# Routing of a mixture of experts: one-hots of four choices in one instruction, from half-precision tables

### What does this kernel compute?

```python
def ffn(x):                       # 2048 tokens, 16 experts, 4 choices each
    logits = x @ router_weight.T + router_bias
    top_val, top_idx = jax.lax.top_k(logits, 4)
    scores = zeros_like(logits).at[arange(T)[:, None], top_idx].set(softmax(top_val))
    gate_up = einsum('th,ehd->etd', x, gate_up_proj) + gate_up_proj_bias[:, None, :]
    gate, up = minimum(gate_up[..., ::2], 7.0), clip(gate_up[..., 1::2], -7.0, 7.0)
    hidden = (up + 1.0) * gate * sigmoid(gate * 1.702)
    out = einsum('etd,edh->eth', hidden, down_proj) + down_proj_bias[:, None, :]
    return (out * scores.T[:, :, None]).sum(axis=0)

x = x + 0.5 * ffn(layernorm(x))
x = x + attn(layernorm(x))
x = x + 0.5 * ffn(layernorm(x))
```

### Which lines change?

The loop over 64 single choices becomes a loop over 16 groups of tokens. One instruction compares the slots of a group's four choices with a table, one its four tile numbers, and one multiplies the tile one-hots by the token's number. The choice is the innermost index of the one-hots, of the tables `iota4` and `iotae`, which GpSimd fills at the start, and of `jf` and `sf`; all of these, and the one-hot over experts `hot`, are in half precision. TensorE reads each choice's one-hots with a step of four elements, and its four matmuls of a group signal once. The ring of one-hots holds 3 groups where it held 8 choices. The expert numbers of the tiles are made within the loop, the sum over choices is taken from the accumulator without a copy, and the sums of the weights come behind `sidx`. GpSimd no longer makes tile one-hots.

```diff
-BATCH2_AT = 6
-GRAMS_AT = 8
-SUMS_AT = GRAMS_AT + GRAMS // 4
-LO_EVERY = 4
+BATCH2_AT = 2
+GRAMS_AT = 2
+SUMS_AT = GRAMS_AT + GRAMS // 16
...
+        iota4 = sb("iota4", [P, P, TOP_K], F16)
+        iotae = sb("iotae", [P, EXPERTS, NT], F16)
...
-        topif = wk_area(256, NT, TOP_K)
-        hot = wk_area(512, TOP_K, EXPERTS, NT)
-        hot2 = wk_area(1536, 2, EXPERTS * NT)
+        topif = wk_area(256, TOP_K * NT // 2).bitcast(F16).rearrange("p (k i) -> p k i", k=TOP_K)
+        hot = wk_area(512, TOP_K * EXPERTS * NT // 2).bitcast(F16).rearrange("p (k e i) -> p k e i", k=TOP_K, e=EXPERTS)
+        hot2 = wk_area(1536, EXPERTS * NT).bitcast(F16).rearrange("p (h n) -> p h n", h=2)
...
-        jf = wk_area(3904, TOP_K * NT)
-        sf = wk_area(3968, TOP_K * NT)
+        jf = wk_area(3904, TOP_K * NT // 2).bitcast(F16).rearrange("p (i k) -> p i k", k=TOP_K)
+        sf = wk_area(3968, TOP_K * NT // 2).bitcast(F16).rearrange("p (i k) -> p i k", k=TOP_K)
...
-        codes = wk_area(4244, TOP_K, TILES)
+        codes = wk_area(4244, TOP_K - 1, TILES)
...
-        RING = 8
-        slot_hot = wk_area(4804, RING * P // 2).bitcast(F16).rearrange("p (r s) -> p r s", r=RING)
-        tile_hot = wk_area(4804 + RING * P // 2, RING * TILES // 2).bitcast(F16).rearrange("p (r s) -> p r s", r=RING)
+        RING = 3
+        slot_hot = wk_area(4804, RING * TOP_K * P // 2).bitcast(F16).rearrange("p (r s k) -> p r s k", r=RING, k=TOP_K)
+        tile_hot = wk_area(1024, RING * TOP_K * TILES // 2).bitcast(F16).rearrange("p (r j k) -> p r j k", r=RING, k=TOP_K)
...
+            pool.wait_ge(const_in, 32)
+            nc.gpsimd.tensor_copy(iota4[:, :, :], iota16.unsqueeze(2).to_broadcast([P, P, TOP_K])).then_inc(iotas_set, 1)
+            nc.gpsimd.tensor_copy(iotae[:, :, :],
+                                  const("iota").unsqueeze(2).to_broadcast([P, EXPERTS, NT])).then_inc(iotas_set, 1)
...
-            def tile_hots(s):
-
-                pool.wait_ge(const_in, 32)
-                pool.wait_ge(s["hot"], 1)
-                for n in range(2, TOP_K * NT, 3):
-                    if n >= RING:
-                        pool.wait_ge(s["place_ps"], n - RING + 1)
-                    nc.gpsimd.tensor_scalar(tile_hot[:, n % RING, :], iota16[:, 0:TILES], jf[:, n:n + 1],
-                                            const("tid1")[:, n % NT:n % NT + 1], ALU.is_equal,
-                                            ALU.mult).then_inc(s["tile_hot_pool"], 1)
...
-                for n in range(TOP_K * NT):
-                    if first and GRAMS_AT <= n < SUMS_AT:
-                        for k in range(4 * (n - GRAMS_AT), 4 * (n - GRAMS_AT) + 4):
+                for i in range(NT):
+                    if first and GRAMS_AT <= i < SUMS_AT:
+                        for k in range(16 * (i - GRAMS_AT), 16 * (i - GRAMS_AT) + 16):
                             gram(3, k)
...
-                    k, i = divmod(n, NT)
-                    nc.tensor.matmul(bank[7][:, k * TILES:(k + 1) * TILES], slot_hot[:, n % RING, :],
-                                     tile_hot[:, n % RING, :], start=(i == 0),
-                                     stop=(i == NT - 1)).then_inc(s["place_ps"], 1)
+                    pe.wait_ge(s["slot_hot"], i + 1)
+                    pe.wait_ge(s["tile_hot"], i + 1)
+                    for k in range(TOP_K):
+                        mm = nc.tensor.matmul(bank[7][:, k * TILES:(k + 1) * TILES], slot_hot[:, i % RING, :, k],
+                                              tile_hot[:, i % RING, :, k], start=(i == 0 and k == 0),
+                                              stop=(i == NT - 1 and k == TOP_K - 1))
+                    mm.then_inc(s["place_ps"], 1)
...
+                dve.wait_ge(iotas_set, 2)
                 step(V.tensor_tensor(hot[:, :, :, :],
-                                     const("iota").unsqueeze(1).unsqueeze(3)
-                                     .to_broadcast([P, TOP_K, EXPERTS, NT]),
-                                     topif.rearrange("p i k -> p k i").unsqueeze(2)
-                                     .to_broadcast([P, TOP_K, EXPERTS, NT]), ALU.is_equal))
+                                     iotae[:, :, :].unsqueeze(1).to_broadcast([P, TOP_K, EXPERTS, NT]),
+                                     topif[:, :, :].unsqueeze(2).to_broadcast([P, TOP_K, EXPERTS, NT]), ALU.is_equal))
...
+                def one_hots(i):
+                    if i >= RING:
+                        dve.wait_ge(s["place_ps"], i - RING + 1)
+                    tiles = tile_hot[:, i % RING]
+                    equal = step(V.tensor_tensor(tiles, iota4[:, 0:TILES, :],
+                                                 jf[:, i, :].unsqueeze(1).to_broadcast([P, TILES, TOP_K]), ALU.is_equal))
+                    V.tensor_tensor(slot_hot[:, i % RING], iota4[:, :, :],
+                                    sf[:, i, :].unsqueeze(1).to_broadcast([P, P, TOP_K]), ALU.is_equal).then_inc(s["slot_hot"], 1)
+                    settled(equal)
+                    tiles = tiles.rearrange("p j k -> p (j k)")
+                    V.tensor_scalar(tiles, tiles, const("tid1")[:, i:i + 1], None, ALU.mult).then_inc(s["tile_hot"], 1)
+
+                for i in range(NT):
+                    if first and i == BATCH2_AT:
                         scales(2)
-                    if first and n == SUMS_AT:
+                    if first and i == SUMS_AT:
                         scales(3)
                         make_table()
-                    if first and n % LO_EVERY == STEP_E and n // LO_EVERY + STEP_E < EXPERTS:
-                        weights_lo(n // LO_EVERY + STEP_E)
-                    if n >= RING:
-                        dve.wait_ge(s["place_ps"], n - RING + 1)
-                    if first or n % 3 != 2:
-                        V.tensor_scalar(tile_hot[:, n % RING, :], iota16[:, 0:TILES], jf[:, n:n + 1],
-                                        const("tid1")[:, n % NT:n % NT + 1], ALU.is_equal,
-                                        ALU.mult).then_inc(s["tile_hot"], 1)
-                    V.tensor_scalar(slot_hot[:, n % RING, :], iota16, sf[:, n:n + 1], None,
-                                    ALU.is_equal).then_inc(s["slot_hot"], 1)
+                    if first and i + STEP_E < EXPERTS:
+                        weights_lo(i + STEP_E)
+                    one_hots(i)
+                    if i == BATCH2_AT:
+                        expert_numbers(s)
+
+                dve.wait_ge(s["place_ps"], NT)
+                place = bank[7][:, 0:TOP_K * TILES].rearrange("p (k j) -> p k j", k=TOP_K)
+                step(V.tensor_reduce(csum, place.rearrange("p k j -> p j k"), AX_X, ALU.add))
+                settled()
+                V.tensor_scalar(gidx[:, :], csum, -1.0, 0.0, ALU.add, ALU.max).then_inc(s["gidx"], 1)
...
                 dve.wait_ge(s["wexp"], 1)
                 step(V.tensor_reduce(wsum, wk[:, :, :], AX_X, ALU.add))
...
-                dve.wait_ge(s["place_ps"], TOP_K * NT)
-                step(V.tensor_copy(codes[:, :, :], bank[7][:, 0:TOP_K * TILES].rearrange("p (k j) -> p k j", k=TOP_K)))
-                settled()
-                step(V.tensor_reduce(csum, codes.rearrange("p k j -> p j k"), AX_X, ALU.add))
```

More of the change, by code:

```diff
@@ L198, in macaron_kernel @@
         ecol = wk_area(4240, 1)
-        wsum = wk_area(448, NT)
-        wrec = wk_area(464, NT)
-        codes = wk_area(4244, TOP_K, TILES)
+        wsum = wk_area(4488, NT)
+        wrec = wk_area(4504, NT)
+        codes = wk_area(4244, TOP_K - 1, TILES)
         csum = wk_area(4564, TILES)
@@ L264, in macaron_kernel @@
         w_loaded = [sem(f"w_loaded{b}") for b in range(NG)]
-        table_set, bias_split, bias_stored, bias_rows, ones_set = map(
-            sem, ("table_set", "bias_split", "bias_stored", "bias_rows", "ones_set"))
+        table_set, bias_split, bias_stored, bias_rows, ones_set, iotas_set = map(
+            sem, ("table_set", "bias_split", "bias_stored", "bias_rows", "ones_set", "iotas_set"))
         w_grams, w_diag, w_sums, w_scales, w_hi, w_lo = map(
@@ L280, in macaron_kernel @@
                "etile gidx sidx xhi xlo tcols gu_ps up prod sig hid ht_ps hid_hi hid_lo y_ps y")
-        ffn = [signals(f"ffn{f}", FFN + (" combined", " combined tile_hot_pool")[f], xn_stored=2, gathered=UNROLL, xturned=UNROLL, scattered=UNROLL,
+        ffn = [signals(f"ffn{f}", FFN + " combined", xn_stored=2, gathered=UNROLL, xturned=UNROLL, scattered=UNROLL,
                        y_back=(YC, YL)[f])
@@ L408, in _ @@
                     rows_lo(s)
-                    tile_hots(s)
                 else:
@@ L1022, in routing @@
                 settled()
-                step(V.tensor_copy(topif[:, :, :], topi[:, :, 0:TOP_K]))
+                step(V.tensor_copy(topif[:, :, :], topi[:, :, 0:TOP_K].rearrange("p i k -> p k i")))
                 V.tensor_tensor(wk[:, :, :], tops[:, :, 0:TOP_K],
@@ L1074, in routing @@
                 settled()
```

(23 more changed lines are left out.)

### Where does the old version spend its time?

One profiled execution on the slowest core, in us unless ns is written; L12 is line 12 of the kernel. 1 busy time (PEld: TensorE's weight loads), 2 busy tenths in 40 slices (PEclk: granted clock), 3 DMA queues, 4 the chain that ended last, 5 costly groups with the idle time before them and its releaser, 6 DMA issues.

```text
span 756.5 us, 13088 instructions
## 1 busy us (share of the span) xinstructions
PE 567.6 (75%) x3302; PEld 356.2 (47%) x3346; DVE 544.4 (72%) x1490; ACT 326.4 (43%) x828; POOL 346.8 (46%) x358
## 2 busy tenths in 40 slices
PE   0882423999999999961997994439999999999800
PEld 0781211566665656541455663214666666665500
DVE  3879995777777777746589855976777777777567
ACT  0332440555555555541564572004555555555400
POOL 0410003577777777740001111445777777777500
PEclk9865555999999999995899895559999999999955
DMA  9691004566657677736113011016676676766478
GB/s 328 228 338 42 0 1 116 128 150 156 157 149 157 155 151 158 147 90 250 55 57 112 1 37 47 1 34 134 153 160 150 151 158 154 159 156 148 98 269 292
DMA packets 117876, 102.67 MB, mean 136 GB/s; under 512 B 92790, under 2 KB 101127, under 8 KB 117808
## 3 DMA queue, kind: packets, MB, share of 16 engines
q1 hardware_dynamic: 98288, 56.04, 27.7%
q0 software_dynamic: 15296, 41.60, 22.0%
q10 hardware_dynamic: 4224, 4.19, 1.6%
HBM read 54.00 MB, written 27.08 MB: 107 GB/s over the span
## 4 chain that ended last, share of the span: by engine, by line
PE 47%; DVE 24%; DMA 10%; POOL 10%; issue 5%; ACT 2%; SPq 1%; DVEq 0%; POOLq 0%; ACTq 0%
PE bank L732 19%; PE bank L753 9%; POOL y_dram L371 5%; POOL work L364 4%; PE bank L811 4%; PE bank L720 4%; DVE wexp L975 4%; DVE X L1173 4%; DVE work L1091 3%; PE bank L741 3%; DVE work L1094 3%; DMA work<-work 3%; DMA work<-y_dram 3%; DMA work<-xn_dram,gidx 2%; PE bank L630 2%
## 5 line engine op out<-in xcount | busy, mean ns | idle before, releaser
L732 PE MATMUL bank<-wexp,work 128*128 x948 | 234.6, 384 | 23.8 <-DMA work<-work 20.7
L364 POOL DMA_INDIRECT work<-xn_dram,gidx x158 | 154.2, 976 | 141.2 <-DVE gidx L1121 87.0
L371 POOL DMA_INDIRECT y_dram<-work,sidx x158 | 158.0, 1000 | 63.7 <-issue 38.4
L1142 DVE TENSOR_SCALAR work<-bank,cols 128x256 f32<-128x256 f32 x158 | 85.8, 543 | 115.8 <-ACT work L482 110.0
L482 ACT ACTIVATE work<-bank,cols 128x256 f32<-128x256 f32 x158 | 74.8, 473 | 159.6 <-ACT cols L489 89.4
L732 PEld LDWEIGHTS bank<-wexp,work 128*128 128x128 f16 x948 | 93.0, 98 | 103.3 <-issue 20.8
L753 PE MATMUL bank<-wexp,work 128*128 x948 | 131.3, 274 | 5.2 <-DVE work L1155 5.1
L753 PEld LDWEIGHTS bank<-wexp,work 128*128 128x128 f16 x948 | 81.3, 97 | 30.7 <-issue 8.4
L720 PE MATMUL bank<-biases,pick 128*128 128x256 bf16 (+1 forms) x276 | 88.9, 322 | 0.0
L505 ACT ACTIVATE work<-bank,cols 128x256 f32<-128x256 f32 x158 | 74.9, 474 | 23.9 <-PE bank L753 9.4
L346 POOL TENSOR_TENSOR xs<-xn,xs 128x1024 f16<-128x1024 f32 x8 | 17.1, 2132 | 143.8 <-ACT xs L435 143.8
(11 more groups left out here) (157 smaller groups left out, 624.3 us busy)
## 6 DMA issues: line engine op xcount, KB each, us to landing
work<-y_dram SPq DMA_DIRECT2D x22, 512.0 KB, 4.1
wexp<-in_w_exp SPq DMA_DIRECT2D x14, 768.0 KB, 8.7
yc<-y_dram SPq DMA_DIRECT2D x10, 512.0 KB, 4.4
xn_dram<-xs ACTq DMA_DIRECT2D x8, 512.0 KB, 3.2
work<-xn_dram,gidx POOLq DMA_INDIRECT x158
work<-work SPq DMA_TRANSPOSE x158, 3.4
y_dram<-work,sidx POOLq DMA_INDIRECT x158
X<-in_x SPq DMA_DIRECT2D x4, 512.0 KB, 7.1
```

Of the source, the lines that this page charges most:

```text
L364: nc.gpsimd.indirect_dma_start(out=xg[:, j % UNROLL, :], out_offset=None, in_=xn_dram, in_offset=bass.IndirectOffsetOnAxis(ap=gidx[:, j:j ...
L371: nc.gpsimd.indirect_dma_start(out=y_dram, out_offset=bass.IndirectOffsetOnAxis(ap=sidx[:, j:j + 1], axis=0), in_=yb[:, j % UNROLL, :], in ...
L732: mm = nc.tensor.matmul(acc, xT[u][:, x, c, :], expert(w, e, c * GU, GU), start=False, stop=(c == C - 1 and (x, w) == PARTS[-1]))
L1142: V.tensor_scalar(up[:, b], gu[:, HID:GU], col(T_ULIM), col(T_UNLIM), ALU.min, ALU.max).then_inc(s["up"], 1)
```

### How fast was the old version?

| | before |
|---|---|
| median of 3 runs | 756.63 us (755.26 to 758.21) |
| the profiled execution | 758.32 us |
| its span | 756.5 us |
| PE busy | 567.6 us (75%) |
| DVE busy | 544.4 us (72%) |
| ACT busy | 326.4 us (43%) |
| POOL busy | 346.8 us (46%) |
| mean granted clock of TensorE | 0.851 |

### What was predicted before the run?

VectorE was taken to pace both routings. Savings of 11.5 + 8.3 + 2 x (2.2 - 0.6 - 1.0 + 1.7) = 24.4 us, less 1.4 us for TensorE, left 23 us: 733.5 us, 8 in 10 between 728 and 747.

### What happened to the run time?

The edit saved 2.8% of the run time.

The changed kernel took 734.13 us (median of 4 runs, 733.60 to 736.33) against 755.94 us before: a ratio of 0.9722, 95% interval 0.9677 to 0.9767. Timed once more on another occasion it took 734.40 us, at a ratio of 0.9703 (0.9659 to 0.9748).

A forecast was written before the change was run, and what follows sets the result against it.

The forecast's parts named there:

- VectorE's time comes off the end one for one: Both routings: no tile-loop work starts before the placing loops end, so what VectorE saves there shortens the kernel equally.
- half precision halves the time of an element: Loops' two-tensor operations: a round of three takes 0.78 us, 12.5 us in all, instead of 1.23 and 19.7 us.
- a failing of the halving: Loops' rounds: half precision brings no faster elements, a round stays at 1.23 us, the kernel takes about 748 us.
- The loops: Placing loops of both routings: save 11.5 and 8.3 us, less 1 us each for expert numbers moved in.
- the ways behind them: Behind each loop: weights' sums, expert numbers and counts' copy leave, about 2.2 us; a wait of some 0.6 us comes.
- the ways ahead of them: Ahead of each loop: the 1.96 us comparison and the two sums behind it lose about 1.7 us.
- The 1.4 us taken off for TensorE: Routing matmuls: saving cut by 1.4 us because four matmuls come at once, read with gaps; 64 were busy 14.09 us.
- The slower side: Loops' rounds: strided weights and broadcast operands could cost over 1.7 us each, about 760 us; slower given 0.03.

### Why was the prediction right, and where it was right by chance?

The main cause: in both routings VectorE sets the time until the gather indices (in the changed kernel it is busy for 57.86 of 61.75 us and for 21.73 of 23.75 us), and the change took 24.5 us out of these two stretches (75.84 to 61.75 us in the first, 34.20 to 23.75 us in the second). 13.9 us of this is the halved time per element of the comparisons in the loops: with the choices' numbers put back into single precision alone, the two loops took 13.9 us longer. They lost as much with these numbers in half precision but standing still along the innermost index. The other 10.6 us are the merging and the shorter ways ahead of and behind the loops.

- **That VectorE's time comes off the end one for one** was right. With the slot comparison of every round made two more times, 64 instructions that nobody needs, the kernel took 757.98 us beside 734.40 us: 23.6 us for 64 x 0.34 = 21.8 us, and the whole gain was gone (the kernel before took 758.47 us beside them).

- **That half precision halves the time of an element** was the largest assumption, since no row of the kernel before showed a two-tensor operation with all operands in half precision. It was right within the loops: 512 elements took 0.33 us to the next start and 320 took 0.24 us, a round 0.785 us where 0.78 was predicted. With the choice's numbers in single precision, or with them standing still innermost, a round took 1.22 us, where 1.23 was worked out for a failing of the halving, and the kernel took 749.81 and 747.06 us, where the prediction had about 748. The Trainium skill (VectorE: DVE Perf Modes, What auto-detection actually checks) has it that a two-source operation reaches its packed mode if every tensor is 16-bit with step one or minus one; by that rule both undone kernels lose the rate, and the traces agree, with 0.60 us against 0.33 us for 512 elements. Only the second operand, the choices' numbers, was undone; what the table's or the result's type is worth alone, no run shows.

- **The terms** of the predicted sum came out near their sizes. The loops lost 10.8 and 7.2 us (predicted 10.5 and 7.3, the expert numbers included), the ways behind them 1.7 us each (predicted 1.6: the sums of the weights, the expert numbers and the copy go, a wait of 0.65 us comes), the ways ahead of them 1.55 us each (predicted 1.7). The sum was predicted as 24.4 us and measured as 24.5 us.

- **The 1.4 us taken off for TensorE** was wrong as a mechanism. The prediction took it off because TensorE's 64 matmuls were busy for 14.09 us in the second loop and four would now come at once, read with gaps. But one matmul's record is 0.25 us long in both kernels. Before, TensorE stood waiting for VectorE ahead of each of the 64, and the records hardly overlapped; now four come together, their records overlap, and the 64 are busy for 7.3 us. The timeline of TensorE in the second loop of the changed kernel (start, duration of four matmuls, idle time before them and what ended it):

```profile
470.46 0.46 PE L696 MATMUL bank<-work 128*128 128x80 f16 x4 [0.32 <-DVE work L1080]
471.24 0.46 PE L696 MATMUL bank<-work 128*128 128x80 f16 x4 [0.32 <-DVE work L1080]
```

  0.46 us of work and 0.32 us of waiting for VectorE in each round: nothing of TensorE shows but the last four matmuls of each loop, for which VectorE waits 0.65 us. A wait of 0.6 us for them stood in the predicted sum already; the further 1.4 us did not come.

- **That the point still fell on the measured time** (733.5 against 734.13 us) is partly chance. The median fell by 21.8 us when the change was first timed (755.94 to 734.13 us) and by 24.1 us the second time (758.47 to 734.40 us), one below and one above the predicted 23 us. In the profiled executions the two tile loops, with what follows each, took 599.6 us before and 599.4 us after, so what keeps the 24.5 us of the routings from being the 22.8 us of the spans is the start of the first routing: it started at 46.89 us before and at 48.81 us after, but at 46.63 us in another execution of the same changed kernel, and between 45.55 and 48.97 us in four variants of it. So the 1.9 us are no fixed cost of the two table copies on GpSimd. Outside the routings all these executions took between 643.9 and 649.95 us; why that varies by some 6 us was not tried.

- **The slower side**, about 760 us if strided weights and broadcast operands made a round of four choices cost over 1.7 us, did not come: a round took 0.785 us, and the worst that an undone layout gave was 1.22 us.

What stays open is how the 10.6 us without the halved element in the loops divide between merging and the shorter ways. Read from the traces it is about 4.1 us in the loops and 6.5 us outside them, but these were not undone one by one. Nearly all of the 4.1 us (3.9 us) lies in the first loop; in the second, where GpSimd had made a third of the tile one-hots before, merging without the halved element would gain next to nothing (20.80 us before; 20.51 us so, of which about 1 us are the expert numbers that moved into the loop).

### What carries over to other kernels?

In this kernel, where VectorE is busy almost without a gap between two dependent stages, its instructions there could be summed by the distance of their starts, and the sum held for the end (21.8 us added, 23.6 us measured). A stage table at fixed landmarks of both traces shows it better than the total, which varied by some us for other reasons. Merging four choices alone brought a round in the first loop from 1.48 to 1.22 us. The larger part, from 1.22 to 0.785 us, came from half precision together with a layout whose innermost index runs in steps of one in every operand, the broadcast one too: here by putting the choice, not the slot, innermost, which costs TensorE next to nothing (0.46 instead of 0.42 us for four matmuls). Before an engine's busy time is taken for a bound, look whether its instructions waited one by one: here the same 64 matmuls were busy for 14.1 us when fed singly and for 7.3 us when fed by fours.

### What was not expected of the hardware?

A two-tensor operation in half precision whose second operand stands still innermost ran exactly as one whose second operand steps by one but is in single precision: 0.67 us for 512 elements in both, 0.60 us to the next start. An innermost run of four elements (the four choices) was enough for the fast rate, 0.33 us to the next start.

The comparison with the experts had cost 1.96 us for 1024 elements in single precision, although another two-tensor operation of as many elements took 1.23 us in the same trace. The slow one read the choices' numbers in steps of four elements (16 bytes); with these numbers packed and in half precision it took 0.68 us. Half the time of the 1.23 us row explains only a part of the gain; the step explains the rest as far as these rows go, but it was not undone alone. The slow row's table also stood still innermost; in the kernel with the choice ahead of the slot that left an operation at about 1.2 ns per element, hardly slower than the 1.1 ns of the 1.23 us row, so this is the lesser suspect. The Trainium skill (SBUF — State Buffer, Door 1: The DMA port swizzle, its note on cachelines) speaks of 16-byte lines of which each is to be hit twice for full bandwidth; by that rule a step of 16 bytes is slow, and the 1.96 us agree.

The sum of 320 counts over the choices, 320 bytes apart, took 0.69 us from a copy in SBUF and 0.49 us straight from the accumulator, so dropping the copy saved its 0.47 us and 0.2 us more. The two rows of the kernel before, which the 0.49 us row of the changed kernel replaces:

```profile
502.77 0.47 DVE L1117 COPY work<-bank 128x320 f32<-128x320 f32 x1
503.27 0.69 DVE L1119 TENSOR_REDUCE work<-work 128x80 f32<-128x320 f32 x1
```
